# The patch norm moved behind the patch embedding in a two-layer vision transformer kernel

### What is the reference?

```python
def _layernorm(x, g, b):
    mu = jnp.mean(x, axis=-1, keepdims=True)
    var = jnp.mean(jnp.square(x - mu), axis=-1, keepdims=True)
    return (x - mu) * jax.lax.rsqrt(var + EPS) * g + b
...
y = _layernorm(patches, ln1_g, ln1_b)          # rows of 768
y = jnp.einsum('bnd,de->bne', y, Wp) + bp      # to rows of 256
y = _layernorm(y, ln2_g, ln2_b)
...
h = _layernorm(h)                              # in front of the attention
```

### What does the change do?

The patches go to TensorE raw. The gained Wp is made free of its column means: TensorE sums its columns, DVE copies the two rows of sums, TensorE spreads them over all partitions, and DVE takes the mean off each of Wp's six blocks. The product is then scaled by one factor per row, in the instruction that adds the bias. The variance of tile 0 stays on DVE; ACT takes those of tiles 1 to 4 in two passes over the 768 numbers. Each tile is turned in two groups of three transposes with a copy for each. The last norm of tiles 0 to 2 goes to ACT, with a shift that DVE works out. The loads come in another order, with four small ones from POOL. The sums of the second layer's weights and three constant tables go from the embedding's end into the units of the attention's second four image pairs.

```diff
+            sp.dma_start(cst[:, 0:CONST_FIRST], const[:, 0:CONST_FIRST]).then_inc(s("in_first"), 16)
             sp.dma_start(patches[:, 0, :], xp[:, 0, :]).then_inc(s("in_patch0"), 16)
-            sp.dma_start(cst[:, 0:CONST_FIRST], const[:, 0:CONST_FIRST]).then_inc(s("in_first"), 16)
-            sp.dma_start(patches[:, 1, :], xp[:, 1, :]).then_inc(s("in_patch1"), 16)
+            sp.dma_start(wp_s[:], Wp[:]).then_inc(s("in_embed"), 16)
             sp.dma_start(ln1_s[:], ln1[:]).then_inc(s("in_embed"), 16)
-            sp.dma_start(wp_s[:], Wp[:]).then_inc(s("in_embed"), 16)
-            for i in range(2, TILES):
+            for i in range(1, TILES):
                 sp.dma_start(patches[:, i, :], xp[:, i, :]).then_inc(s(f"in_patch{i}"), 16)
-            for dst, src in ((bp_s, bp), (ln2g_s, ln2_g)):
-                sp.dma_start(dst[:], src.rearrange("(a d) -> a d", a=1).to_broadcast([P, D])).then_inc(s("in_rows"), 16)
-            sp.dma_start(cls_s[:], cls_ln2b[:]).then_inc(s("in_rows"), 16)
-            sp.dma_start(cst[:, CONST_FIRST:], const[:, CONST_FIRST:]).then_inc(s("in_const"), 16)
-            sp.dma_start(cst_rows[:], const_rows[:]).then_inc(s("in_const"), 16)
             sp.dma_start(wa0_s[:], wa0[:]).then_inc(s("in_attn0"), 16)
             sp.dma_start(ba0_s[:], ba0[:]).then_inc(s("in_attn0"), 16)
+            sp.dma_start(cst[:, CONST_FIRST:], const[:, CONST_FIRST:]).then_inc(s("in_const"), 16)
+            sp.dma_start(cst_rows[:, 0:ROWS], const_rows[:, 0:ROWS]).then_inc(s("in_const"), 16)
...
+        def loads_gpsimd(pool):
+            pool.dma_start(cst_rows[0:2, ROWS:], const_rows[0:2, ROWS:]).then_inc(s("in_rows"), 16)
+            pool.dma_start(cls_s[:], cls_ln2b[:]).then_inc(s("in_rows"), 16)
+            for dst, src in ((bp_s, bp), (ln2g_s, ln2_g)):
+                pool.dma_start(dst[:], src.rearrange("(a d) -> a d", a=1).to_broadcast([P, D])).then_inc(s("in_rows"), 16)
...
-        EMBED_STAGES = [("patch", 0), ("patch", 1), ("patch_norm", 0), ("patch", 2), ("patch_norm", 1), ("patch", 3), ("patch_norm", 2),
-                        ("patch", 4), ("patch_norm", 3), ("bias", 0), ("y", 0), ("patch_norm", 4), ("y", 1), ("h", 0), ("y", 2), ("x", 0),
-                        ("h", 1), ("y", 3), ("x", 1), ("h", 2), ("y", 4), ("x", 2), ("h", 3), ("h", 4), ("x", 3), ("weights", 0), ("x", 4)]
+        EMBED_STAGES = [("patch", 0), ("weights", 0), ("y", 0), ("h", 0), ("y", 1), ("shift", 0), ("y", 2), ("h", 1), ("y", 3), ("shift", 1),
+                        ("h", 2), ("y", 4), ("shift", 2), ("h", 3), ("h", 4), ("x", 3), ("x", 4)]
+        EMBED_POWERS = [("patch", 0), ("patch", 1), ("y", 0), ("patch", 2), ("h", 0), ("patch", 3), ("y", 1), ("y", 2), ("patch", 4), ("h", 1),
+                        ("y", 3), ("h", 2), ("y", 4), ("h", 3), ("h", 4)]
         POWERS_OF = {"patch": 0, "y": 1, "h": 2}
         NORMS = 3 * TILES
-        EMBED_POWERS = [stage for stage in EMBED_STAGES if stage[0] in POWERS_OF]
+        NORMS_VECTOR = 2 * TILES + 1
+        EMBED_ON_SCALAR = 3
...
-                elif stage == "patch_norm":
+                elif stage == "weights":
+                    dve.wait_ge(s("sums_ps"), 1)
+                    nc.vector.tensor_copy(sums_s[:], bank(0, 2)[:, 0:D]).then_inc(s("sums"), 1)
+                    dve.wait_ge(s("sums_ps"), 2)
+                    for c in range(PC):
+                        dve.wait_ge(s("wpg_ready"), c + 1)
+                        nc.vector.scalar_tensor_tensor(out=wpg_s[:, c, :], in0=bank(1)[:, 0:D], scalar=-1.0 / PD, in1=wpg_s[:, c, :],
+                                                       op0=ALU.mult, op1=ALU.add).then_inc(s("wp_centred"), 1)
+                    dve.wait_ge(s("in_rows"), 64)
+                    dve.wait_ge(s("sums_ps"), 3)
+                    nc.vector.tensor_tensor(bp_s[:], bank(5)[:, 0:D], bp_s[:], ALU.add).then_inc(s("bias_row"), 1)
+                    dve.wait_ge(s("bias_row"), 1)
...
-                elif stage == "bias":
-                    dve.wait_ge(s("in_rows"), 48)
-                    dve.wait_ge(s("bias_ps"), 1)
-                    nc.vector.tensor_tensor(bp_s[:], psum[:, 7, 0:D], bp_s[:], ALU.add).then_inc(s("bias_row"), 1)
-                    dve.wait_ge(s("bias_row"), 1)
-                elif stage == "weights":
-                    weight_means_vector(dve)
-                elif stage == "y":
                     dve.wait_ge(s("y_ps"), i + 1)
-                    nc.vector.tensor_tensor(x[:, i, :], psum[:, 4 + i % 2, 0:D], bp_s[:], ALU.add).then_inc(s("y_read"), 1)
+                    nc.vector.scalar_tensor_tensor(out=x[:, i, :], in0=y_bank(i), scalar=rstd_of("patch", i), in1=bp_s[:],
+                                                   op0=ALU.mult, op1=ALU.add).then_inc(s("y_read"), 1)
...
+                elif stage == "shift":
+                    power_done("h", i)
+                    nc.vector.scalar_tensor_tensor(out=shift3[:, i:i + 1], in0=rstd_of("h", i), scalar=-1.0, in1=mean_of("h", i),
+                                                   op0=ALU.mult, op1=ALU.mult).then_inc(s("shift3_ready"), 1)
...
+            measured, varied = 0, 0
+            for kind, i in EMBED_POWERS:
                 k = POWERS_OF[kind]
-                pool.wait_ge(s("veps_ready"), n + 1)
+                if kind == "patch" and i > 0:
+                    varied += 1
+                    pool.wait_ge(s("patch_var"), varied)
+                    nc.gpsimd.tensor_scalar(veps3[:, k, i:i + 1], patch_var[:, i:i + 1], EPS, None, ALU.add).then_inc(s("pool_own"), 1)
+                    pool.wait_ge(s("pool_own"), varied)
+                else:
+                    measured += 1
+                    pool.wait_ge(s("veps_ready"), measured)
...
+            def turn_copies(i):
+                for g in (2 * i, 2 * i + 1):
+                    act.wait_ge(s("patchT_ps"), g + 1)
+                    nc.scalar.activation(patch_part(g), patch_bank(g).rearrange("p (c n) -> p c n", n=P), ACT.Copy).then_inc(s("patchT"), 1)
+            def variance(i):
+                act.wait_ge(s(f"in_patch{i}"), 16)
+                do(nc.scalar.activation(junk, patches[:, i, :], ACT.Copy, accum_out=patch_sum[:, i:i + 1]))
+                do(nc.scalar.activation(patch_mean[:, i:i + 1], patch_sum[:, i:i + 1], ACT.Copy, scale=-float(PD) ** -1.5))
+                nc.scalar.activation(junk, patches[:, i, :], ACT.Square, bias=patch_mean[:, i:i + 1], scale=float(PD) ** -0.5,
+                                     accum_out=patch_var[:, i:i + 1]).then_inc(s("patch_var"), 1)
+                act.wait_ge(s("patch_var"), i)
+            turn_copies(0)
             act.wait_ge(s("in_embed"), 32)
             for c in range(PC):
                 nc.scalar.activation(wpg_s[:, c, :], wp_s[:, c, :], ACT.Copy, scale=ln1_s[:, 0, c:c + 1]).then_inc(s("wpg_ready"), 1)
-            for i in range(TILES):
-                act.wait_ge(s("patchT_ps"), i + 1)
-                nc.scalar.activation(patchT[:, :, i * P:(i + 1) * P], patch_banks(i).rearrange("p (c n) -> p c n", n=P),
-                                     ACT.Copy).then_inc(s("patchT"), 1)
-                if i == 0:
-                    act.wait_ge(s("in_first"), 16)
-                    nc.scalar.activation(identb[:], ident, ACT.Copy)
+            turn_copies(1)
+            variance(1)
+            turn_copies(2)
+            act.wait_ge(s("in_first"), 16)
+            nc.scalar.activation(identb[:], ident, ACT.Copy)
+            turn_copies(3)
+            variance(2)
+            turn_copies(4)
+            variance(3)
+            variance(4)
+            for i in range(EMBED_ON_SCALAR):
+                act.wait_ge(s("shift3_ready"), i + 1)
+                nc.scalar.activation(x[:, i, :], h[:, i, :], ACT.Identity, bias=shift3[:, i:i + 1],
+                                     scale=rstd3[:, POWERS_OF["h"], i:i + 1]).then_inc(s("x_scaled"), 1)
+        def constants_scalar(act):
             act.wait_ge(s("in_const"), 32)
             nc.scalar.activation(earlier_b[:], table("earlier"), ACT.Copy)
             nc.scalar.activation(ones_b[:], table("ones"), ACT.Copy)
             nc.scalar.activation(causal_b[:], table("causal"), ACT.Copy).then_inc(s("identb_ready"), 1)
-            quant_weights_scalar(act)
...
-            def turn(i):
-                pe.wait_ge(s("patch_normed"), i + 1)
-                if i >= 2:
-                    pe.wait_ge(s("patchT"), i - 1)
-                for c in range(PC):
-                    last = nc.tensor.transpose(patch_banks(i)[:, c * P:(c + 1) * P], patches[:, i, c * P:(c + 1) * P], ident)
-                last.then_inc(s("patchT_ps"), 1)
             def embed(i):
-                pe.wait_ge(s("patchT"), i + 1)
-                if i == 0:
-                    pe.wait_ge(s("wpg_ready"), PC)
+                pe.wait_ge(s("patchT"), 2 * i + 2)
                 if i >= 2:
                     pe.wait_ge(s("y_read"), i - 1)
                 for c in range(PC):
```

(140 more changed lines are left out.)

26 lines of the change are left out of this document (9 added, 17 removed).

### Where does the old version spend its time?

How to read it: one execution, slowest core, us unless ns; L and a number is a source line. 1 busy time by engine, 2 the same in 40 slices (tenths; PEclk the granted TensorE clock), 3 DMA queues, 4 the chain that set the end, 5 groups by cost and what they waited for, 6 DMA issues and landing times.

```text
span 358.8 us, 8066 instructions
## 1 busy us (share of the span) xinstructions
PE 331.2 (92%) x3070; PEld 284.9 (79%) x3070; DVE 195.1 (54%) x564; ACT 131.4 (37%) x302; POOL 80.6 (22%) x119
## 2 busy tenths in 40 slices
PE   7999988899999999997688998699999999999994
PEld 5876866678698899994466776577999999998993
DVE  6878488677771334317655789857422242232234
ACT  1542655475453334431453674133111122111220
POOL 1323195530232001014225410110500000000041
PEclk9998999699899999999899999955999999999999
DMA  7950107995985941453960002950348897338813
GB/s 257 284 158 0 59 27 239 336 421 205 421 332 190 364 132 53 131 202 101 415 261 2 2 0 62 426 216 2 110 140 294 344 361 296 137 102 321 340 48 110
DMA packets 20788, 70.89 MB, mean 198 GB/s; under 512 B 4402, under 2 KB 13188, under 8 KB 15764
## 3 DMA queue, kind: packets, MB, share of 16 engines
q1 hardware_dynamic: 19028, 65.75, 49.8%
q0 software_dynamic: 1728, 4.72, 3.8%
HBM read 61.56 MB, written 7.69 MB: 193 GB/s over the span
## 4 chain that ended last, share of the span: by engine, by line
PE 64%; DVE 15%; DMA 8%; ACT 4%; issue 3%; POOL 3%; SPq 1%; POOLq 0%; DVEq 0%; ACTq 0%
PE psum L1227 20%; PE psum L1236 13%; PE psum L647 5%; PE psum L518 4%; DMA xw<-slots_in 3%; PE psum L761 2%; PE psum L587 2%; DVE srec L844 2%; PE psum L641 2%; PE psum L1206 2%; DMA arena<-xp 2%; DVE sc L838 2%; DVE smax L834 2%; PE psum L986 2%; PE psum L774 2%
## 5 line engine op out<-in xcount | busy, mean ns | idle before, releaser
L1227 PEld LDWEIGHTS psum<-xwT,arena 128*128 128x128 f32 x736 | 84.3, 192 | 1.2 <-issue 0.5
L1227 PE MATMUL psum<-xwT,arena 128*128 128x128 f32 x736 | 84.7, 275 | 0.1
L1236 PE MATMUL psum<-arena,prob 128*128 128x256 f32 x272 | 61.5, 379 | 0.0
L1236 PEld LDWEIGHTS psum<-arena,prob 128*128 128x128 f32 x272 | 50.4, 190 | 6.1
L1376 ACT ACTIVATE act_a<-psum 128x128 f32<-128x128 f32 x72 | 20.0, 277 | 82.9 <-PE psum L1227 82.3
L1298 DVE TENSOR_TENSOR prob<-psum,act_a 128x128 f32<-128x128 f32 x72 | 21.0, 292 | 43.9 <-ACT act_a L1376 43.9
L1369 ACT ACTIVATE prob<-psum,par_s 128x128 f32<-128x128 f32 x64 | 23.5, 367 | 36.3 <-PE psum L1227 31.8
L1121 POOL DMA_DIRECT2D slots_out<-zw x15 | 8.4, 557 | 125.5 <-DVE zw L1309 80.8
L587 PE MATMUL psum<-causal_b,identb 128*128 128x296 bf16 x169 | 30.3, 317 | 2.1 <-DMA xd_z<-slots_out,slot_gi 1.2
L587 PEld LDWEIGHTS psum<-causal_b,identb 128*128 128x128 bf16 x169 | 16.4, 107 | 9.2 <-DMA xd_z<-slots_out,slot_gi 1.6
L884 POOL TENSOR_TENSOR arena<-arena,cst 128x296 f32<-128x296 f32 x32 | 21.7, 697 | 0.0
(11 more groups left out here) (236 smaller groups left out, 514.7 us busy)
## 6 DMA issues: line engine op xcount, KB each, us to landing
arena<-w SPq DMA_DIRECT2D x28, 1024.0 KB, 10.2
arena<-w SPq DMA_DIRECT2D x10, 2048.0 KB, 8.1
arena<-xp SPq DMA_DIRECT2D x5, 384.0 KB, 6.7
slots_out<-zw POOLq DMA_DIRECT2D x15, 128.0 KB, 6.5
xw<-slots_in SPq DMA_DIRECT2D x15, 128.0 KB, 3.7
slots_in<-zero SPq DMA_DIRECT2D x1, 1792.0 KB, 7.1
slots_out<-zero SPq DMA_DIRECT2D x1, 1792.0 KB, 12.9
arena<-arena SPq DMA_DIRECT2D x16, 74.0 KB, 1.9
```

Source lines behind the costliest of these rows:

```text
L1227: last = nc.tensor.matmul(bank(1 + f % 4)[:, part * WIN:(part + 1) * WIN], w1v[:, k, part * FF + f * P:part * FF + (f + 1) * P], rows[:, k ...
L1236: last = nc.tensor.matmul(bank(into)[:, 0:D], hid[:, f, :], w2v[:, f, :], start=(f == 0), stop=(f == FC - 1))
```

### How fast was the old version?

| what | before |
|---|---|
| median of 3 runs | 358.14 us (352.88 to 359.97) |
| span of the profiled execution | 358.8 us |
| PE, DVE, ACT, POOL busy | 92%, 54%, 37%, 22% of the span |
| share of PE in the chain that ended last | 64% |
| DVE, DMA, ACT, POOL in that chain | 15%, 8%, 4%, 3% |

### What happened to the run time?

Change in run time: +3.4%.

The changed kernel takes 366.65 us (median of 4 runs, 365.10 to 371.54) against 357.40 for the kernel before (352.88 to 359.97): 9.25 us more, a ratio of 1.0338 with a 95% interval of 1.0276 to 1.0400. It is slower. The profiled executions differ by less, 364.6 against 358.8 us: behind the last of the eight softmax maxima of the first attention the profiled execution of the kernel before took 277.4 us, that of the changed kernel 274.8.

A forecast was written before the change was run, and what follows sets the result against it. The prediction took TensorE to set the pace where the change acts. Its terms, -0.5 (products) + 3.5 (projections' start) + 2 (first scores) - 1 (moved sums), gave +4 us: 362 us, range 354 to 368.

The forecast's parts named there:

- The products do not move: Embedding: TensorE's 17.8 us of work stays; the five products end near 30.3 us instead of 30.80, a gain of about 0.5.
- The statistics on ScalarE hold up the tail: Between embedding products and projections: late variances and powers held on GpSimd start the projections near 37.5 instead of 34.02, +3.5 us.
- ScalarE's weight sums among the attention's copies: Attention: four weight sums and three constants among four copies add about 4 us of ScalarE work, delaying first scores by 2.
- the moved TensorE sums: Attention: the sums moved there on TensorE save about 1 us.
- the two savings: The forecast's negative terms: 0.5 us from embedding products ending earlier and 1 us from the moved TensorE sums.

### Why the prediction missed the size

The forecast was 362 us, 4 more than before, and most likely within 2%; the kernel took 366.65, 9.25 us more than 357.40, and is slower by 2.8 to 4.0%. The direction held and the time lies in the stated range of 354 to 368, but less than half the loss was forecast.

**The main cause** is three new waits, none of them the arithmetic of the column-centred weights. Up to the last softmax maximum of the first attention the change cost 8.48 us in the traces: 4.52 between the last embedding product and the first projection, 1.87 from there to the first scores' maximum, 2.65 at the head of the softmax loop, 0.24 in the embedding, less 0.80 in the loop. The first is a wait for ScalarE's statistics and for GpSimd's powers behind them, the second mostly one for ScalarE's copies between weight sums, the third one for a copy on VectorE. With three small moves and the change otherwise kept (the powers on GpSimd in another order, ScalarE's sums earlier, one copy on VectorE earlier) the kernel took 360.87 us: 5.78 of the 9.25 came back.

**The products do not move: nearly right, wrong sign.** The forecast let them end 0.5 us earlier; they ended at 31.04 us instead of 30.80. The centring passes were cheaper than forecast, 2.08 us for six instead of 0.48 each, but a wait for four loads issued by GpSimd stood in front of them (0.74 us in this profile, up to 2.47 in others). The gain was also counted twice: it was already contained in the start of the projections, which the forecast gave as a time of its own.

**The statistics on ScalarE hold up the tail: right in mechanism, short in size.** Forecast were 2.2 us for one variance, a power of y of tile 1 held on GpSimd until 29.5 us, and a start of the projections at 37.5. Measured were 2.24 us, about 30.1 (when VectorE went on after 3.13 us idle), and 38.78: 4.76 later than before where 3.5 was forecast. With the variances taken by VectorE again, and the powers raised in its order, the stretch from the last product to the projections fell from 7.74 to 2.62 us and the kernel took 362.79 us. With the order on GpSimd alone changed it fell to 4.99.

**ScalarE's weight sums among the attention's copies: right in mechanism, the size partly luck.** Forecast was a delay of 2 us for the first scores; 1.87 were measured. But only 1.29 of them lie among the copies, from the end of the first 24 projection matmuls to the first maximum (11.42 us instead of 10.13). The other 0.58 are these matmuls, which took 8.42 us instead of 7.84 at a lowered clock. When the sums were taken earlier, 10.14 us were measured for the copies' part; that run took 366.20 us all the same.

**The step that failed: the moved TensorE sums were to save 1 us.** They brought a wait instead. The diff puts VectorE's copy of the raw sums behind its second rotation and lets TensorE wait for it ahead of the softmax loop; the forecast saw the work leave the embedding and did not ask what waits for it at its new place. TensorE stood idle for 4.37 us, and the third maximum came 2.65 us later, counted from the first, than in the kernel before. The granted clock was 0.71 in the 5 us around the end of that wait and 0.60 in the next 5. How much of that is the wait's doing stays open: the profile of the kernel before shows 0.50 and 0.86 in its own loop, without the wait. With that copy moved ahead of the rotation, and nothing else, the kernel took 363.01 us: 3.64 less, nearly as much as the return of the statistics to VectorE gave back (3.86).

The saving of 1 us was also counted twice. In the kernel before these matmuls took 1.21 us between the last product and the projections (31.42 to 32.63 us), so a start of the projections given as a time already contains what leaves there. Without the two savings the forecast's own terms add up to +5.5 us.

**What stays open.** With the three moves the kernel is still 2.99 us over the kernel before (ratio 1.0132, interval 1.0009 to 1.0256), although its profile up to the last maximum is 0.54 us shorter. The clock can account for most of that contradiction: from the third to the eighth maximum the profile of the kernel before took 19.77 us, at granted clocks of 0.50 and 0.86 in part of it, and the kernel with the three moves 16.90 at the full clock. With 16.90 there as well, the kernel before would come to 78.50 us up to the last maximum, an estimate, and the three moves would cost 2.33. How often the kernel before runs its loop at the lower clock, one profile does not tell.

Of these 2.33 us, 2.01 are the tail of 5.23 us against 3.22. ScalarE sets it in that profile: its last variance ends at 30.97 us, and the three scaled rows, with the moved sums between them, end at 35.29. The statistics on VectorE together with the two other moves were not run. How much the wait for GpSimd's loads takes on the average, the runs do not tell.

### What carries over to other kernels?

Moving work off a busy stage is paid for where it lands: look at its new place for who waits for its result, and place the hand-over (here one copy of 0.17 us) ahead of long work of its engine that does not need it. When one engine raises numbers for several producers in one fixed order, sort that order by when each is ready and who stands idle for it; a late producer in front holds up all behind it. A statistic that costs 1.5 us on a half-idle engine is not made cheaper by two passes of another engine that has the stage's copies to make as well. And read the granted clock of both profiles before taking the difference of two stretches: here 0.58 us of an apparent cost lay in the clock, and an apparent gain of 0.80 stood against a loop that the kernel before had run at a lowered one.

### What did the runs show of the hardware?

A pass on ScalarE that sums its row comes with a separate read of the accumulator, 0.19 to 0.20 us each; with the mean, one variance of 768 numbers is five instructions and 2.24 us, where VectorE's own is 1.08 + 0.24 + 0.15 us for tile 0.

The clock fell in some executions and not in others after nearly the same idle time of TensorE: 1.02 us ahead of the row constants were followed by a first product of 2.76 us in one kernel, 1.03 us by one of 4.12 in another. The column sums just before took 2.75 us in both, so the cost of such a wait cannot be read from one profile.

The first 24 projection matmuls took 6.22 us in the one profile whose granted clock was 1.00 throughout them, and 7.71 to 8.42 us in the seven others, where it was lower for part of them.

Two loads of 128 KB that GpSimd issued at 2.65 and 3.24 us took 7.0 and 8.0 us to land in the changed kernel's profile, beside the large loads of SyncE's queue, and the later one up to 9.2 us in other profiles.
